# Attention scores: row maxima read from PSUM, the maximum carried as a ninth row of the product

### What does this kernel compute?

```python
def wl_step(acc, wl):                       # 16 wavelengths
    cpm, iw = wl                            # cos of a phase for each head, a weight
    Qw, Kw = Q * cpm, K * cpm               # Q, K: 4 x 16 heads x 1024 x 8
    scores = einsum('bhqd,bhkd->bhqk', Qw, Kw) * SCALE
    scores = scores * cos(KERR * scores * scores)
    out = einsum('bhqk,bhkd->bhqd', softmax(scores), V)
    return acc + out * iw
x = layernorm(x + (acc / 16) @ Wo + bo)
logits = x @ router_w + router_b            # 8 experts and one pass-through gate
gates = top-2 of softmax(logits)
y = experts: gelu(x @ w1[e]) @ w2[e]        # 128 -> 512 -> 128
out = layernorm(x + sum(gates[e] * y[e]) + gates[8] * x)
```

### Which lines change?

The queries and keys of a head are stored in DRAM as nine rows, eight of data and a ninth that is zero for q and one for k, and each head's nine rows are loaded four times, into rows 0, 32, 64 and 96 on. A first product with the eight rows gives the scores with queries on the partitions; VectorE reduces each tile straight from PSUM to row maxima (slots 0 to 3). TensorE spreads the row maxima (slot 4), VectorE adds them with a minus sign into the ninth row of q (slot 5), and a second product with nine rows gives the scores less the maximum with keys on the partitions, which VectorE copies to SBUF (slots 6 to 9). The masked keys, the column maxima, the transposes and the subtraction are gone. The FFN slices move to slots 11 to 14, and the polynomial exponentials stand in every odd slot.

```diff
+ROWS = 9
+GROUPS = 4
+ROW_USE = KT
+USES = 2 * KT + 1
+QK_LOADS = 16 * 2 * GROUPS
...
+    q_dram = nc.dram_tensor("q_scratch", (NH, ROWS, S), FP32, kind="Internal").ap()
+    k_dram = nc.dram_tensor("k_scratch", (NH, ROWS, S), FP32, kind="Internal").ap()
...
+            sp.wait_ge(edges_made, 2)
+            sp.dma_start(q_dram[:, D, :], numer[0:NH, :, :].rearrange("p a s -> p (a s)")).then_inc(edges_stored, 16)
+            sp.dma_start(k_dram[:, D, :], vprobs[0:NH, :, :].rearrange("p a s -> p (a s)")).then_inc(edges_stored, 16)
...
                 pool.sem_inc(started, START)
+            nc.gpsimd.memset(numer[0:NH, :, :], 0.0).then_inc(edges_made, 1)
...
+            nc.gpsimd.affine_select(out=row_select[:, :], in_=row_select[:, :], compare_op=ALU.is_equal, fill=0.0,
+                                    base=-D, pattern=[[-(P // GROUPS), GROUPS]], channel_multiplier=1)
...
+            nc.vector.tensor_reduce(row_sign[:, :], row_select[:, :], axis=AX.X, op=ALU.max, negate=True)
...
+        def load_head(sp, m):
+
+            for g in range(GROUPS):
+                rows = slice(g * (P // GROUPS), g * (P // GROUPS) + ROWS)
+                sp.dma_start(head_q[rows, :], q_dram[bass.ds(m, 1)].rearrange("o r s -> (o r) s")).then_inc(qk_loaded, 16)
+                sp.dma_start(head_k[rows, :], k_dram[bass.ds(m, 1)].rearrange("o r s -> (o r) s")).then_inc(qk_loaded, 16)
...
+            with sp.Fori(1, H + 1) as m:
+                sp.wait_ge(sc_full, USES * m)
+                load_head(sp, m)
+            sp.wait_ge(vh_ready, H)
+            load_v(sp, 1)
+            sp.wait_ge(sc_full, USES * (H + 1))
+            load_head(sp, H + 1)
...
+                if ahead:
+                    m = 2 * (i + FIRST_PAIR) + 2
+                    sp.wait_ge(sc_full, USES * m)
+                    load_head(sp, m)
+                if values is not None:
+                    sp.wait_ge(vh_ready, H * values)
+                    load_v(sp, values)
+                sp.wait_ge(tile_hidden, 4 * (i + 1))
+                sp.dma_start(tile_w[:, :], w2.rearrange("p e c d -> p (e c d)")).then_inc(tile_w2, 16)
+                if ahead:
+                    sp.wait_ge(sc_full, USES * (m + 1))
+                    load_head(sp, m + 1)
...
-                            act.wait_ge(diff_ready, KT * n + CK * (half + 1))
+                            act.wait_ge(sc_free, USES * n + ROW_USE + 1 + CK * (half + 1))
...
-        def score_tile(pe, m, k, first=False):
-
-            if k == 0:
-                pe.wait_ge(km_ready, m + 1)
-                if not first:
-                    pe.wait_ge(sc_free, SP_FREES * m)
-            elif k == 1:
-                if not first:
-                    pe.wait_ge(diff_ready, KT * m)
-            else:
-                pe.wait_ge(sc_free, SP_FREES * m + k - 1)
-            for half in range(2):
-                cols = slice(half * HALF, (half + 1) * HALF)
-                last = nc.tensor.matmul(sc[:, k % 2, cols], km[:, k * P:(k + 1) * P], qt[:, cols], start=True, stop=True)
-            last.then_inc(sc_full, 1)
-
-        def transpose_colmax(pe, m, tile_no=None):
-            pe.wait_ge(colmax_ready, m + 1)
-            if tile_no is not None:
-                pe.wait_ge(tile_hidden_copied, 4 * tile_no + 3)
-            for t in range(KT):
-                last = nc.tensor.transpose(sc[:, 0, t * P:(t + 1) * P], colmax[:, t * P:(t + 1) * P], ident[:, :])
-            last.then_inc(sc_full, 1)
-
-        def broadcast_rowmax(pe, m, slot_read=None):
-
-            pe.wait_ge(sc_free, SP_FREES * (m + 1))
+        def slot_of(use):
+            return sc[:, use % 2, :]
+
+        def max_tile(pe, m, t, slot_read=None):
+
+            if t == 0:
+                pe.wait_ge(qk_loaded, QK_LOADS * (m + 1))
+            if t >= 2:
+                pe.wait_ge(sc_free, USES * m + t - 1)
+            elif t == 0 and not (isinstance(m, int) and m == 0):
+                pe.wait_ge(sc_free, USES * m)
             if slot_read is not None:
                 pe.wait_ge(*slot_read)
+            for half in range(2):
+                first = (2 * (t % 2) + half) * (P // GROUPS)
+                cols = slice(half * HALF, (half + 1) * HALF)
+                last = nc.tensor.matmul(slot_of(t)[:, cols], head_q[first:first + D, t * P:(t + 1) * P],
+                                        head_k[first:first + D, cols], start=True, stop=True)
+            last.then_inc(sc_full, 1)
+
+        def broadcast_rowmax(pe, m):
+
+            pe.wait_ge(sc_free, USES * m + KT)
             for t in range(KT):
-                last = nc.tensor.matmul(sc[:, 1, t * P:(t + 1) * P], rowmax[:, t:t + 1].to_broadcast([P, P]),
+                last = nc.tensor.matmul(slot_of(ROW_USE)[:, t * P:(t + 1) * P], rowmax[:, t:t + 1].to_broadcast([P, P]),
                                         ident[:, :], start=True, stop=True)
+            last.then_inc(sc_full, 1)
+
+        def shifted_tile(pe, m, k):
+
+            use = ROW_USE + 1 + k
+            pe.wait_ge(sc_free, USES * m + max(use - 1, ROW_USE + 1))
+            for half in range(2):
+                first = (2 * (k % 2) + half) * (P // GROUPS)
+                cols = slice(half * HALF, (half + 1) * HALF)
+                last = nc.tensor.matmul(slot_of(use)[:, cols], head_k[first:first + ROWS, k * P:(k + 1) * P],
+                                        head_q[first:first + ROWS, cols], start=True, stop=True)
...
-                            broadcast_rowmax(pe, nxt, [None, (tile_hidden_copied, 4 * tile_no + 4), (tile_added, tile_no + 1)][part]
-                                             if tile_no is not None else None)
+                    at = 4 * quad + wi
+                    if more:
+                        if at == 0 and tile_no is not None:
+                            max_tile(pe, n + 1, 0, (tile_hidden_copied, 4 * tile_no + 3) if part == 2 else None)
+                            max_tile(pe, n + 1, 1, (tile_hidden_copied, 4 * tile_no + 4) if part == 2 else (tile_added, tile_no + START))
+                        elif at < 4:
+                            max_tile(pe, n + 1, 2 * at)
+                            max_tile(pe, n + 1, 2 * at + 1)
+                        elif at == 4:
+                            broadcast_rowmax(pe, n + 1)
+                        elif 6 <= at < 10:
+                            shifted_tile(pe, n + 1, 2 * (at - 6))
+                            shifted_tile(pe, n + 1, 2 * (at - 6) + 1)
                     if tile_no is not None and part == 1:
                         if quad == 1 and wi:
                             if wi == 1:
@@ -642,58 +687,41 @@
                                 tile_projection(pe, tile_no)
                             else:
                                 tile_transpose(pe, tile_no)
-                        elif quad == 2:
-                            tile_slice(pe, tile_no, nxt, wi)
-                    if tile_no is not None and part == 2 and quad == 2:
-                        tile_part_two(pe, tile_no, nxt, wi)
+                        elif 11 <= at < 15:
+                            tile_slice(pe, tile_no, n + 1, at - 11)
+                    if tile_no is not None and part == 2 and 11 <= at < 15:
+                        tile_part_two(pe, tile_no, n + 1 if more else n, at - 11)
...
-        def mask_keys(dve, m, first=False):
-            if not first:
-                dve.wait_ge(sc_full, SP_FULLS * m - 1)
-            dve.wait_ge(qk_loaded, 32 * (m // H + 1) if not first else 32)
-            nc.vector.tensor_scalar(km[:, :], kt_[:, :], headmask[:, bass.ds(m % H, 1)], None, ALU.mult).then_inc(km_ready, 1)
+                head_products(pe, n, i, 1)
+                head_products(pe, n + 1, i, 2)
+            head_products(pe, NH - 2, PAIRS - FIRST_PAIR - 1, 1)
+            head_products(pe, NH - 1, PAIRS - FIRST_PAIR - 1, 2, more=False)
+
+        def reduce_max(dve, m, t):
+            dve.wait_ge(sc_full, USES * m + t + 1)
+            nc.vector.tensor_reduce(rowmax[:, t:t + 1], sc[:, t % 2, :], axis=AX.X, op=ALU.max).then_inc(sc_free, 1)
+
+        def set_row(dve, m):
+            dve.wait_ge(sc_full, USES * m + ROW_USE + 1)
+            nc.vector.scalar_tensor_tensor(head_q[:, :], sc[:, ROW_USE % 2, :], row_sign[:, 0:1], head_q[:, :],
+                                           ALU.mult, ALU.add).then_inc(sc_free, 1)
 
         def copy_scores(dve, m, k):
-            dve.wait_ge(sc_full, SP_FULLS * m + k + 1)
-            nc.vector.tensor_copy(scores[:, bass.ds(m % 2, 1), k, :].rearrange("p o s -> p (o s)"), sc[:, k % 2, :]).then_inc(sc_free, 1)
-
-        def column_max(dve, m, r):
-
-            dve.wait_ge(sc_free, SP_FREES * m + KT)
-            apart(dve)
-            last = nc.vector.tensor_reduce(colmax[:, r * QG:(r + 1) * QG],
-                                           scores[:, bass.ds(m % 2, 1), :, r * QG:(r + 1) * QG].rearrange("p o k q -> p (o q) k"),
```

(164 more changed lines are left out.)

23 lines of the change are left out of this document (2 added, 21 removed).

### What does the profiler show before the change?

The page is one execution under the profiler, slowest core; times in us unless marked ns, Lnnn a source line. Parts: engine busy times, 40 slices in busy tenths (PEclk is TensorE's granted clock), DMA queues, the critical chain, the costliest instruction groups (busy, mean ns, idle before and its releaser), DMA issues.

```text
span 7846.0 us, 120046 instructions
## 1 busy us (share of the span) xinstructions
PE 6089.0 (78%) x42436; PEld 2309.7 (29%) x42436; DVE 6425.3 (82%) x9807; ACT 7197.4 (92%) x2227; POOL 30.2 (0%) x108
## 2 busy tenths in 40 slices
PE   5777777777777777787877877877778777777777
PEld 2222222222232332332323323323233232332325
DVE  5888888888888888888888888888888888888873
ACT  3999999999999999999999999999999999999993
POOL 0000000000000000000000000000000000000000
PEclk8999999999999999898998989989899899999998
DMA  1000000000000000000000000000000000000000
GB/s 54 1 1 1 1 1 1 1 4 19 24 23 13 24 24 12 23 12 31 27 12 24 22 14 24 12 24 23 20 27 18 18 23 13 24 24 12 23 11 33
DMA packets 32188, 136.43 MB, mean 17 GB/s; under 512 B 3456, under 2 KB 21760, under 8 KB 25216
## 3 DMA queue, kind: packets, MB, share of 16 engines
q1 hardware_dynamic: 30848, 126.91, 4.4%
q0 software_dynamic: 768, 1.57, 0.1%
HBM read 117.98 MB, written 10.49 MB: 16 GB/s over the span
## 4 chain that ended last, share of the span: by engine, by line
DVE 33%; ACT 24%; issue 21%; PE 19%; ACTq 3%; DVEq 1%; DMA 0%; SPq 0%
ACT ring L484 23%; PE pv L550 11%; DVE km L681 7%; DVE vprobs L719 5%; DVE scores L696 5%; ACTq L479 2%; PE sc L515 2%; PE sc L532 2%; DVE vprobs L717 2%; DVE vrest L713 2%; DVE scores L675 1%; DVE numer L726 1%; DVE tile_h L771 1%; DVE vpower L712 1%; DVE vprobs L716 1%
## 5 line engine op out<-in xcount | busy, mean ns | idle before, releaser
L484 ACT ACTIVATE ring<-scores 128x4096 f32<-128x4096 f32 (+3 forms) x2048 | 6992.1, 3500 | 446.8 <-DVE scores L696 219.7
L550 PE MATMUL pv<-ring,vh 128*32 128x512 f32 x31744 | 3959.7, 628 | 1121.7 <-ACT ring L484 1031.9
L550 PEld LDWEIGHTS pv<-ring,vh 128*32 128x32 f32 x31744 | 991.9, 114 | 3709.6 <-issue 2233.7
L719 DVE SCALAR_TENSOR_TENSOR vprobs<-vprobs,vrest 128x512 f32<-128x512 f32 x1536 | 1062.9, 692 | 52.3
L515 PE MATMUL sc<-qt,km 128*128 128x512 f32 x2048 | 1009.5, 616 | 7.6 <-DVE km L671 7.6
L681 DVE TENSOR_REDUCE km<-scores 128x256 f32<-128x2048 f32 (+1 forms) x256 | 987.0, 3857 | 0.1
L675 DVE COPY scores<-sc 128x1024 f32<-128x1024 f32 (+1 forms) x512 | 624.0, 1219 | 220.5 <-PE sc L515 220.5
L696 DVE TENSOR_TENSOR scores<-scores,sc 128x1024 f32<-128x1024 f32 (+1 forms) x512 | 588.5, 1213 | 124.3 <-PE sc L532 124.3
L550 PE MATMUL pv<-vprobs,vh 128*32 128x512 f32 x1024 | 540.5, 610 | 125.7 <-DVE vprobs L720 125.7
L726 DVE COPY numer<-pv 128x512 f32<-128x512 f32 x512 | 350.2, 684 | 343.9 <-PE pv L550 339.5
L515 PEld LDWEIGHTS sc<-qt,km 128*128 128x128 f32 x2048 | 348.5, 189 | 627.4 <-issue 599.1
(11 more groups left out here) (153 smaller groups left out, 2682.9 us busy)
## 6 DMA issues: line engine op xcount, KB each, us to landing
tile_w<-in_L_ffn_w SPq DMA_DIRECT2D x48, 2048.0 KB, 7.8
ring<-in_L_ffn_w SPq DMA_DIRECT2D x2, 2048.0 KB, 11.4
scores<-in_L_attn_x SPq DMA_DIRECT2D x4, 512.0 KB, 4.2
qt_scratch<-qt SPq DMA_DIRECT2D x4, 512.0 KB, 2.6
kt_scratch<-kt_ SPq DMA_DIRECT2D x4, 512.0 KB, 2.6
v_scratch<-vv SPq DMA_DIRECT2D x4, 512.0 KB, 2.9
qt<-qt_scratch SPq DMA_DIRECT2D x4, 512.0 KB, 3.7
kt_<-kt_scratch SPq DMA_DIRECT2D x4, 512.0 KB, 4.5
```

Of the source, the lines that this page charges most:

```text
L484: nc.scalar.activation(ring[:, i % SLOTS, 0:cols], scores[:, bass.ds(n % 2, 1), half * CK:(half + 1) * CK, :].rearrange("p o k s -> p (o k ...
L550: last = nc.tensor.matmul(pv[g * VC:(g + 1) * VC, pair % 2, :], vh[:, buf, half * CK + k, :], probs, start=(half == 0 and k == 0), stop=(h ...
L719: then(nc.vector.scalar_tensor_tensor(probs, probs, coefficient, rest, ALU.add, ALU.mult))
```

### What were the times without the change?

| | |
|---|---|
| runs | 7847.56, 7853.22, 7853.93 us (median 7853.22) |
| span of the profiled execution (its own time is given by this span alone) | 7846.0 us |
| busy ScalarE (ACT) | 7197.4 us, 92% |
| busy VectorE (DVE) | 6425.3 us, 82% |
| busy TensorE (PE) | 6089.0 us, 78% |
| ring chunk on ScalarE (L484) | 2048 instructions, mean 3500 ns |
| score copy from PSUM (L675) | 512 instructions, mean 1219 ns |

### What was expected?

The prediction took ScalarE to bound the kernel, with time to win only in the FFN heads and the start. It summed 171 + 20 + about 115 = 306 us saved, giving about 7545 us, range 7465 to 7660.

### Did it help?

Run time went down by 4.0%.

The changed kernel takes 7540.59 us (median of 4 runs, 7536.29 to 7542.42) against 7851.48 us before: a ratio of 0.9604, 95% interval 0.9591 to 0.9618, or 311 us less. The profiled execution has a span of 7538.4 us.

The account below looks back on a forecast made before the run.

Parts of the forecast that it names:

- 171 us of waits on the subtraction: ScalarE's waits on VectorE's row-maximum subtraction, without the start's 48.7 us, should vanish: 171 us.
- 20 us of the start: At the kernel's start, about 20 us of ScalarE's 48.7 us wait on the subtraction should vanish.
- 115 us of waits on TensorE: Of ScalarE's 215 us of waits on TensorE giving back ring slots, about 115 us should go.
- ScalarE bounds it, and only the FFN heads have time to win: ScalarE busy 992.47 of 1000 us in the first sixteen heads, 930.47 later; only later heads and the start hold time.
- 14 us less VectorE work in each head: Column maxima and subtractions, about 25 us, leave VectorE; PSUM maxima and a row update add 11 us.
- the reason that stood first: Finished scores copied by slot 9 of 16, not in slots 13 and 14, so waits on the subtraction vanish (171 us).
- the scores being ready by slot 9: VectorE copies the finished scores by slot 9 of 16 instead of in slots 13 and 14; called more important.
- Half of the 215 us of waits on TensorE stay: ScalarE's waits on TensorE giving back ring slots, 215 us, expected to remain by half.
- the layer norm and the router in slots 5 to 8: The tile's work handed back and forth there was expected to keep half of the 215 us of TensorE waits.
- The row groups overlap: TensorE's second products, in four groups of 32 rows, expected to overlap like the value products' column groups (32 in 3.64 us).
- The prediction's rival: Row groups do not overlap, slots exceed 6.8 us, ScalarE stalls some 5 us in all 64 heads: 7880 us; slower 0.06.

### Why was the prediction right?

The forecast was 7545 us (7465 to 7660); 7540.59 us was measured.

**The sum.** The forecast added 171 us of waits on the subtraction, 20 us of the start and 115 us of waits on TensorE. These came to 171, 11.5 and 106 us, or 289 of the 311. (The 115 stood for half of 215, which is 107.5.) The rest was not forecast: ScalarE's chunks took 13 us less (6979.3 us against 6992.1), and 10 us of other waits ahead of them are gone. That the total came within 5 us is in part luck.

**The main cause.** Before, VectorE's four column maxima (3857 ns each) stood in the very slots of the FFN slices, and the subtractions in the slots behind them. In heads with FFN work VectorE came late to what TensorE needed, TensorE late to what ScalarE's ring needed, and ScalarE stood idle some 16 us in every pair of heads. The change takes that work away there. With four such maxima put back beside the FFN slices, and everything else left changed, the kernel took 7833.4 us: 293 of the 311 us were lost again, with ScalarE's waits on TensorE at 397 us instead of 109. With the same four maxima in earlier slots, away from the FFN slices, it took 7612.2 us. So what counted was the place of the work more than its amount. TensorE's smaller load is not enough by itself: with the maxima put back it was still busy 393 us less than before (5696.0 against 6089.0), and the gain was gone.

This shows that VectorE's load late in a head is enough to lose the gain. It does not show that each old wait had this cause: the waits came back in another shape, as one of about 10.8 us behind most tiles' ends, where the kernel before had seven of 0.4 to 3.9 us in a pair. Nor is it the FFN slices alone: heads without FFN work also lost some, 25.4 us of waits in the first sixteen heads against 2.6. What the later FFN slots are worth by themselves was not tried apart from the rest.

**ScalarE bounds it, and only the FFN heads have time to win: right.** It was busy 992.47 us of 1000 in the early heads and is busy 994.63 now; in the FFN heads it went from 930.47 to 982.15.

**14 us less VectorE work in each head: right.** It is 15.1 us (969 us over 64 heads). The maxima over the same scores cost 602.5 us as contiguous reads of PSUM and 987.0 us as strided reads of SBUF. The Trainium skill's page "VectorE: DVE Perf Modes", Rules for kernel authors, says to expect the plain 1x speed of `tensor_reduce` on a hot path and to consider restructuring. No run here compares its modes. Here the operation stayed and its order of reading and its source changed together, and it took 0.61 of the time; which of the two did it was not tried.

**171 us of waits on the subtraction vanish: right in size, but not for the reason that stood first.** The prediction put weight on the scores being ready by slot 9. With the scores ready early but let go only in slots 13 and 14, the kernel took 7546.8 us, which is no measurable loss. Adding the late release to the four maxima beside the FFN slices changed 7833.4 to 7840.4 us and only moved 70 us of ScalarE's wait from TensorE to VectorE's signal. So the waits on the subtraction before were most likely VectorE's lateness under another name; no run of the kernel before shows it directly.

**20 us of the start: 11.5 us.** ScalarE's first chunk begins at 120.55 us instead of 132.08. Its wait there fell by 15 us, but the work ahead of it ends some 3.5 us later (its exponential table is loaded at 85.53 us, and was at 82.05).

**Half of the 215 us of waits on TensorE stay: right in size (109.3 us), wrong in place.** The prediction put the remainder on the layer norm and the router in slots 5 to 8. That place costs ScalarE 0.54 to 0.60 us in 22 of the 24 pairs and 20 us over the run. The head's start behind a tile's end costs 3.0 to 4.0 us at each of 23 places, 86 us in all. There, in the head start read, TensorE first waits 2.26 us for VectorE's last copy and then 4.31 us for GpSimd's copy of the values, and then runs the first value products at a mean granted clock of 0.60, in 5.96 us instead of 3.64. Moving GpSimd's copy ahead of the output store did not win these waits back. The kernel took 7579.7 us, 39 us more: TensorE then waited for ScalarE's chunk instead and ran the products again at the lower clock (0.56), and in 13 of 22 pairs the stall at the router grew from 0.6 us to between 3.6 and 3.9, which makes 40 us.

So the place that the prediction named is near its limit without being the limit here. With the four maxima in earlier slots it costs 3.6 to 3.8 us in each of the 22 pairs, and that is 68 of the 72 us which that kernel lost. Which of the causes at the head's start makes up the 86 us stays open.

**The row groups overlap: right, and more hung on it than the forecast said.** Eight instructions in four row groups take 1.14 us; in one row group they take 3.70 us, and the kernel then takes 8362.8 us, slower than before by 6.5%. The prediction's rival, row groups that do not overlap and a ScalarE that stalls in every head, was priced at 7880 us. Its slot of over 6.8 us was right (7.2 us). It left out the clock: in that run TensorE was busy 90% of the span at a mean granted clock of 0.866, against 74% and 0.939, and where the clock had fallen 27 value products took 4.90 us instead of 3.21. How much of the difference of 483 us from the rival's price the clock makes was not isolated. The Trainium skill's page "TensorE: Matmul & The Clock Gate", Part 3 on packing small matmuls, says that products in different 32-row groups run at the same time, and gives 3.07 times for four with 32 rows each; the trace, with eight rows each, agrees with 3.70 / 1.14, or 3.2 times.

### What carries over to other kernels?

When the bounding engine idles only in some stages, look for the helper engine's heaviest instructions in those stages and for what it delivers late. Here the same 15 us of VectorE work in each head cost 293 us beside the FFN slices at the head's end and 72 us some slots earlier. A wait that names one producer may be the lateness of an engine further back; here, letting the scores go later cost nothing measurable as long as that engine was on time. A small contraction should be laid out in separate row groups before it is doubled: in one row group the second product made this kernel 6.5% slower than before instead of 4% faster.

### What did the runs show of the hardware?

- Removing one wait of TensorE made the kernel slower (7540.6 to 7579.7 us). The loss lies at the router, in 13 of 22 pairs; in nine of these the granted clock was also near its lower level a little earlier (0.57, where the changed kernel had 1.00).
- Equal idle times of TensorE came out at different clocks: after 3.11 us, 32 products took 6.45 us at 0.55 in one kernel and 3.64 us at 1.00 in the other.
- With all score products in one row group the granted clock fell to 0.50 while TensorE was busy without a gap, after 17 us without a gap at 1.00.
- The same number of score elements was reduced in 987.0 us from strided SBUF and in 602.5 us from contiguous PSUM; stride and memory changed together.
- Products with eight or nine rows in four row groups ran 3.2 times as fast as in one group, in float32.
